# Four column tiles of 32 in place of two of 64 for the output layer's products

### Which function is being tuned?

```python
def step(prev_delta, xk):
    fk, k = xk
    d = jnp.where(k == 0, fk[:, 3], prev_delta)
    fk = fk.at[:, 3].set(d)
    fe = _tower(fk[:, :4], fw_in, fb_in, flat_blocks)     # h = leaky(x @ w_in + b_in), then two blocks
    pe = _tower(fk[:, 4:], pw_in, pb_in, path_blocks)     # h = leaky(leaky(h @ w1 + b1) @ w2 + b2 + h)
    h = _leaky(jnp.concatenate([fe, pe], axis=-1) @ cw1 + cb1)
    delta = jax.nn.sigmoid(h @ cw2 + cb2)[:, 0]
    return (delta, delta)
```

### What was edited?

The helper `tiles` takes the width of a tile as a parameter. The calls that add the output layer's weights (`cw2_signed`) pass 32; these are two per step, one for each stream. The product that puts the bias into the same bank, and all others, keep 64.

```diff
-TILE = 64
+TILE, OUT_TILE = 64, 32
...
-            def tiles(dst, w, src, start):
-                for at in range(0, HID, TILE):
-                    last = pe.matmul(dst[at:at + TILE, :], w[:, at:at + TILE], src, start=start, stop=True,
+            def tiles(dst, w, src, start, tile=TILE):
+                for at in range(0, HID, tile):
+                    last = pe.matmul(dst[at:at + tile, :], w[:, at:at + tile], src, start=start, stop=True,
                                      skip_group_check=True)
                 return last
...
-            def layer_on(k, which, dst, name, s_src, src, s_done):
+            def layer_on(k, which, dst, name, s_src, src, s_done, tile=TILE):
                 pe.wait_ge(s_src[which], k + 1)
-                onto(half(dst, which), name, half(src, which)).then_inc(s_done[which], 1)
+                tiles(half(dst, which), weight[name], half(src, which), False, tile).then_inc(s_done[which], 1)
...
-                    layer_on(k - 1, "B", z_out, "cw2_signed", s_l_head, l_head, s_out)
+                    layer_on(k - 1, "B", z_out, "cw2_signed", s_l_head, l_head, s_out, OUT_TILE)
...
-                layer_on(k, "A", z_out, "cw2_signed", s_l_head, l_head, s_out)
+                layer_on(k, "A", z_out, "cw2_signed", s_l_head, l_head, s_out, OUT_TILE)
...
-            layer_on(STEPS - 1, "B", z_out, "cw2_signed", s_l_head, l_head, s_out)
+            layer_on(STEPS - 1, "B", z_out, "cw2_signed", s_l_head, l_head, s_out, OUT_TILE)
```

### What does the profiler show before the change?

How to read it: one execution, slowest core, us unless ns; L and a number is a source line. 1 busy time by engine, 2 the same in 40 slices (tenths; PEclk the granted TensorE clock), 3 DMA queues, 4 the chain that set the end, 5 groups by cost and what they waited for, 6 DMA issues and landing times.

```text
span 512.1 us, 31459 instructions; the slowest of 8 cores (509.2 to 512.1 us)
## 1 busy us (share of the span) xinstructions
PE 505.4 (99%) x13857; PEld 479.6 (94%) x13857; DVE 342.6 (67%) x1423; ACT 334.7 (65%) x1741; POOL 8.2 (2%) x10
## 2 busy tenths in 40 slices
PE   8899999999999999999999999999999999999997
PEld 6899999999999999999999999999999999999997
DVE  6476666766766766766766766766666666666662
ACT  5366666666666666666666666666666666666665
POOL 6000000000000000000000000000000000000000
PEclk9799999999999999999999999999999999999999
DMA  4000000000000000000000000000000000000000
GB/s 102 5 3 4 5 4 4 5 4 3 5 4 4 4 4 3 4 4 4 4 4 4 4 4 5 4 4 4 4 4 6 4 4 4 4 4 5 4 3 5
DMA packets 1278, 3.36 MB, mean 7 GB/s; under 512 B 420, under 2 KB 964, under 8 KB 1126
## 3 DMA queue, kind: packets, MB, share of 16 engines
q1 hardware_dynamic: 806, 1.28, 1.2%
q10 hardware_dynamic: 336, 0.05, 0.1%
HBM read 1.31 MB, written 0.03 MB: 3 GB/s over the span
## 4 chain that ended last, share of the span: by engine, by line
PE 98%; issue 1%; ACT 0%; DVE 0%; ACTq 0%
PE ps_path L428 19%; PE ps_1a L428 17%; PE ps_2b L428 14%; PE ps_head L428 13%; PE ps_2a L428 12%; PE ps_1b L428 12%; PE ps_out L428 10%; ACT res L239 0%; PE ps_head L480 0%; PE ps_1a L469 0%; DVE warm L314 0%; PE ps_head L469 0%; PE ps_2a L469 0%; PE ps_1b L469 0%; PE ps_2b L469 0%
## 5 line engine op out<-in xcount | busy, mean ns | idle before, releaser
L363 DVE TENSOR_TENSOR most_in<-sigma,minus_ring 128x32 f32<-128x32 f32 x256 | 49.3, 192 | 109.1 <-ACT sigma L276 108.9
L239 ACT ACTIVATE l_1a<-ps_1a 128x32 f32<-128x32 f32 x256 | 50.5, 197 | 48.6 <-PE ps_1a L428 42.6
L428 PE MATMUL ps_1b<-l_1a,hidden_w 128*64 128x32 f32 x1024 | 77.8, 231 | 0.0
L428 PE MATMUL ps_2a<-res,hidden_w 128*64 128x32 f32 x1024 | 77.3, 230 | 0.2
L428 PE MATMUL ps_1a<-most_in,sized_w 128*64 128x32 f32 x1024 | 73.1, 221 | 2.2 <-issue 2.2
L428 PE MATMUL ps_2b<-res,identity 128*64 128x32 f32 x1024 | 73.9, 223 | 0.0
L428 PE MATMUL ps_out<-l_head,sized_w 128*64 128x32 f32 x1024 | 73.2, 222 | 0.3 <-ACT l_head L239 0.3
L428 PE MATMUL ps_1a<-sigma,sized_w 128*64 128x32 f32 x1024 | 73.1, 222 | 0.0
L239 ACT ACTIVATE res<-ps_1b 128x32 f32<-128x32 f32 x256 | 50.5, 197 | 34.5 <-PE ps_1b L428 24.5
L428 PE MATMUL ps_head<-res,hidden_w 128*64 128x32 f32 x1024 | 71.2, 218 | 0.3
L368 DVE SCALAR_TENSOR_TENSOR f_in<-most_in,pos_size,rest_in 128x32 f32<-128x32 f32 x256 | 64.5, 252 | 9.0
(11 more groups left out here) (95 smaller groups left out, 1195.3 us busy)
## 6 DMA issues: line engine op xcount, KB each, us to landing
hidden_w<-hidden SPq DMA_DIRECT2D x4, 128.0 KB, 3.5
x_all<-x SPq DMA_DIRECT2D x1, 390.0 KB
hidden_w<-hidden SPq DMA_DIRECT2D x1, 256.0 KB, 3.9
x_all<-x SPq DMA_DIRECT2D x1, 64.0 KB, 2.3
out<-delta SPq DMA_DIRECT2D x3, 8.0 KB
in_w<-inputs ACTq DMA_DIRECT2D x1, 32.0 KB, 2.5
columns_sb<-columns ACTq DMA_DIRECT2D x1, 5.5 KB, 2.4
x_w_T_sb<-x_w_T ACTq DMA_DIRECT2D x1, 16.0 KB, 3.4
```

Source lines behind the costliest of these rows:

```text
L239: return act.activation(dst, src, ACT.Prelu, bias=0.0, scale=1.0, alpha=NEG)
L363: dve.tensor_tensor(half(most_in, which), of, half(ring(minus_ring, k), which), ALU.max)\
L428: last = pe.matmul(dst[at:at + TILE, :], w[:, at:at + TILE], src, start=start, stop=True, skip_group_check=True)
```

### What were the times without the change?

| | |
|---|---|
| time, median of 3 runs | 513.14 us (512.55 to 514.36) |
| profiled execution, its time | 513.86 us |
| profiled execution, span of the slowest core | 512.1 us (cores: 509.2 to 512.1) |
| TensorE matmul busy (PE) | 505.4 us, 99%, 13857 records |
| TensorE weight load busy (PEld) | 479.6 us, 94%, 13857 records |
| VectorE busy (DVE) | 342.6 us, 67% |
| ScalarE busy (ACT) | 334.7 us, 65% |
| output layer's share of the chain of waits (`ps_out`, L428) | 10% |

### What was expected?

The prediction took the latency of a call to bound the kernel, with TensorE nearly full beside it. One hop a step, 128 x 0.02 = 2.6 us, perhaps as much again, led to 515.5 us, range 510.5 to 522.

### Did it help?

| | before | after |
|---|---|---|
| time, median | 513.69 us (4 runs: 512.55 to 514.36) | 549.07 us (4 runs: 547.7 to 551.61) |
| profiled execution, its time | 513.86 us | 549.96 us |
| its span, slowest core | 512.1 us | 548.1 us |

What follows compares the result with a forecast made beforehand.

Steps and rivals of the forecast that it cites:

- a chain of hops: Stream A's 3.87 us step: the next engine takes up each product some 0.31 us after its start; this latency bounds.
- counting one hop a step: Output product's hop, one per stream: both run side by side, so one counted per step, 128 x 0.02 = 2.6 us.
- lengthen the call's latency by 20 to 25 ns: Output call: four more starts add some 40 ns, the narrower load returns about 15, leaving 20 to 25 ns per hop.
- perhaps as much again: Behind A's output product: a longer call also pushes path work and B's head product, which may add another 2.6 us.
- the sum's premise: Output call: priced from its own eight matmuls and eight weight loads, at 20 to 25 ns per hop.
- The way to the other side: Output calls: four tiles stream at no cost in starts, saving 27 ns a step, 3.5 us; faster by over 0.3%: 0.24.
- its rivals: Output calls, in the experiments: the number of records, or narrow tiles slow in themselves, costs the time; no chance given.

### Why was the prediction wrong?

The main cause of the loss is the change of tile width inside TensorE's program, not the matmuls that the change adds. A product of another width than the one ahead of it does not start as close behind it. In the changed kernel the first load of stream A's output call comes 0.27 us after the first load of the product ahead, in place of 0.12, and the next product's first load 0.20 us after the output call's, in place of 0.11 to 0.12. Where the neighbours were narrow too, that wait was not there: with all products in tiles of 32 the distances were 0.12 and 0.10, and with a run of seven narrow calls from A's output call to B's the one behind A's call was 0.05. A border, a place where the width changes, thus costs some 0.15 us ahead of A's call, and some 0.10 to 0.15 behind it against what a narrow call takes. There are four borders a step, in part hidden behind waits for ScalarE: ahead of stream B's call the distance was 0.24 us, but still 0.21 where that call was 64 wide as its neighbours are and only A's was narrow. The Trainium skill states a rule for this in "TensorEngine Tiling (Array Packing)", under Key Properties: "Changing tiling mode (not just tile) drains the TensorE". The trace agrees, as far as starts can show it, at 0.27 us against 0.12; the ends of matmuls are modelled.

- That the step is a chain of hops, with TensorE nearly full beside it, held in part: the step of A grew from 3.87 to 4.12 us, by a later start of A's output call (0.09 us) and by TensorE's longer stretch around B's output call (0.18 us). So counting one hop a step, because both streams run side by side, was wrong: B's output call lengthens A's step too, and with only A's call narrow a third of the loss was gone.
- That four more records lengthen the call's latency by 20 to 25 ns held: from the first matmul to the sigmoid it went from 0.31 to 0.33 us. Its price was put at 2.6 us for the whole kernel, and perhaps as much again. With four narrow records in place of eight, half of the output features left out, the kernel took 539.63 us; the other four and their columns are thus worth some 9 us. That a longer call also pushes what stands behind it in both streams is the likely reason.
- The step that failed is the sum's premise that the output call could be priced by itself, from its own records and loads. It took for granted that calls of 32 and of 64 follow one another as closely as calls of one width. None of the rows that it was worked out from shows a border between two widths, and the sum had no term for one; it is the larger part, about 28 of the 35 us by the run with four narrow records.
- The way to the other side, that the narrower loads would save 27 ns a step, failed as well, and its 509.7 us lay outside the stated range. The loads did become shorter, 108 ns in place of 135, but a call that stands behind a border does not start earlier for it.

What tells the border from its rivals: two loads and two matmuls of 128 columns, fewer records than before and none of them narrow, took 577.4 us, with the same 0.27 us ahead of the call, beside a call that was slower in itself. Eight records without a change of width, each weight loaded twice, took 536.75 us, but there the wait ahead stayed at 0.12 us and the call itself grew, to 0.41 us up to the sigmoid. With A's output call alone at 32 the kernel took 535.67 us, about two thirds of the loss for half of the borders; A's call holds up B's as well. With that run of seven narrow calls, two borders a step in place of four, it took 545.2 us, less than the changed kernel by about 1% though it has more narrow calls. The wait was gone where the border was gone: about half of its steps took 3.98 us, against 4.13 in the changed kernel and 3.86 before. The other half were slower, in part with gaps in TensorE's loads that no semaphore explains, and the cause of these is open.

### What carries over to other kernels?

Keep one tile width through a stretch in which TensorE's calls follow one another closely; a single call in another width pays for it, here about 0.15 us ahead of the call, whether it was wider or narrower, and for the narrower one 0.10 to 0.15 behind it too, against a call of about 0.12 us. Look for it in the distance between first weight loads of successive calls: busy shares and the chain of waits put this time down to TensorE's work. Before pricing a changed call by its own records, ask what its neighbours must be for it to overlap with them.

### What did the runs show of the hardware that was not expected?

- With all products in tiles of 32 the kernel took 821.41 us. TensorE's loads stopped 218 times for 1.4 us on average (298.9 us in all) with no semaphore to explain it, as often as the instruction queue moved a packet of 16 KB. One packet came every 3.8 us (822.3 / 218). With seven narrow calls a step it was one every 4.0 us (546.4 us, 137 packets), and the loads' waits for issue came to 16.7 us; before the change one every 4.7 us (512.1 us, 110 packets), with some 5 us of such waits. So cutting the products finer brought such stops in these kernels; that the supply of instructions is behind them is inferred from these counts.
- With all products in tiles of 32 the mean granted clock of the slowest core was 0.919, against 0.993 before.
- Apart from the gaps, narrow calls among narrow ones are no slower than wide ones: eight loads and eight matmuls of 32 columns let the next call in after 0.10 us, where four of 64 took 0.11 to 0.12 and eight of 64 took 0.23.
- A load of 128 columns had a median record of 189 ns, against 135 for 64 and 108 for 32.
